# Causal and window masks of an attention kernel moved from VectorE to TensorE, and the down projection's copies out of PSUM moved to ScalarE

### What is the reference?

```python
xn = _layernorm(x, axis=-1)                       # x: 2 x 4096 x 2048, float32
# attention
q, k, v = (xn @ Wq), (xn @ Wk), (xn @ Wv)         # 16 heads of 128
scores = jnp.einsum('bqhd,bkhd->bhqk', q, k)
diff = pos[:, None] - pos[None, :]
mask = (diff < 0) | (diff >= 2048)
scores = jnp.where(mask[None, None], -jnp.inf, scores)
attn = jax.nn.softmax(scores / np.sqrt(128), axis=-1)
s = jnp.einsum('bhqk,bkhd->bqhd', attn, v).reshape(b, s, 2048) @ Wo
# feed-forward, hidden size 8192
xq = activation_quant(rms_norm(xn))
p = _silu(xq @ sign(W_g).T) * (xq @ sign(W_u).T)
g = _silu(p @ sign(W_d).T)
x = x + s * g
```

### What does the change do?

Where a step needs a triangle, TensorE adds a matrix of 0 and -1e9 to 128 columns of the scores in PSUM, by a matmul with the identity, in the same accumulation group and ahead of `exp`. VectorE's multiply by the triangle, its semaphore and the waits on it are left out. The copies of the finished down projection out of PSUM (`down_out`) are made by ScalarE, and stand in its queue at the same steps `i` at which they stood in VectorE's.

```diff
@@ -31,6 +31,7 @@
 LN_EPS = 1e-5
 RMS_EPS = 1e-8
 PAD_BIAS = -88.0
+MASK = -1.0e9
 
 
 P0 = 0
@@ -110,11 +111,6 @@
     if j < 16:
         return 0, 512
     return 128 * (j - 16), 512
-
-
-def masked_upto(g):
-    a, n = divmod(g, J)
-    return 8 * a + max(0, n - 11)
 
 
 def build_program():
@@ -237,7 +233,6 @@
         s_kv = [sem(f"s_kv{i}") for i in range(2)]
         s_s = sem("s_s")
         s_ex = sem("s_ex")
-        s_msk = sem("s_msk")
         s_den = sem("s_den")
         s_av = sem("s_av")
         s_dnm = sem("s_dnm")
@@ -383,18 +378,21 @@
                     pe.wait_ge(s_ex, g - 2)
                 kcol = kvq(h) + qb * 512 + 128 * j
                 qcol = kvq(h) + 6144 + qb * 512
-                pe.matmul(PS[g % 3][:, c0:c1], AR[:, kcol:kcol + 128],
-                          AR[:, qcol + c0:qcol + c1], start=True, stop=True).then_inc(s_s, 1)
+                ins = pe.matmul(PS[g % 3][:, c0:c1], AR[:, kcol:kcol + 128],
+                                AR[:, qcol + c0:qcol + c1], start=True, stop=(n < 12))
+                if n >= 12:
+                    lo = c1 - 128 if n < 16 else c0
+                    which = 0 if n < 16 else 128
+                    ins = pe.matmul(PS[g % 3][:, lo:lo + 128], ident[:], tri[:, which:which + 128],
+                                    start=False, stop=True)
+                ins.then_inc(s_s, 1)
 
             def attend(g):
                 a, n = divmod(g, J)
                 h, qb = divmod(a, QB)
                 j = ORDER[n]
                 c0, c1 = key_range(j)
-                if n >= 12:
-                    pe.wait_ge(s_msk, masked_upto(g))
-                else:
-                    pe.wait_ge(s_ex, g + 1)
+                pe.wait_ge(s_ex, g + 1)
                 if n == 0 and a >= 2:
                     pe.wait_ge(s_ctx, a - 1)
                 vcol = kvq(h) + 3072 + (qb * 4 + j) * 128
@@ -556,12 +554,6 @@
                 a, n = divmod(g, J)
                 c0, c1 = key_range(ORDER[n])
                 dve.wait_ge(s_ex, g + 1)
-                if n >= 12:
-                    lo = c1 - 128 if n < 16 else c0
-                    which = 0 if n < 16 else 128
-                    dve.tensor_tensor(ptile(g, lo, lo + 128), ptile(g, lo, lo + 128),
-                                      tri[:, which:which + 128], ALU.mult).then_inc(s_msk, 1)
-                    dve.wait_ge(s_msk, masked_upto(g))
                 if n == 0:
                     return
                 if n == 1:
@@ -583,21 +575,7 @@
                     dve.wait_ge(s_cst_o[a % 2], 16 * (a // 2))
                 dve.tensor_tensor(cstage(a), PS[3 + a % 2][:], rden, ALU.mult).then_inc(s_ctx, 1)
 
-            def down_out(db, qb):
-                if qb == 0:
-                    dve.wait_ge(s_dn0, db + 1)
-                    if db >= 2:
-                        dve.wait_ge(s_yst[db % 2], 16 * (db // 2))
-                else:
-                    dve.wait_ge(s_dc, 4 * (db + 1))
-                dve.tensor_copy(ystage(db)[:, qb * 512:(qb + 1) * 512],
-                                PS[6 + qb][:]).then_inc(s_yev, 1)
-
             for i in range(1024 + LAG):
-                if i < 1024 and i % FC == FC - 1:
-                    down_out(i // FC, 0)
-                if i >= LAG and (i - LAG) % FC == FC - 1:
-                    down_out((i - LAG) // FC, 1)
                 for g in range(steps_upto(i - 1), steps_upto(i)):
                     accumulate(g)
                     if g % J == 7 and g >= J:
@@ -702,8 +680,22 @@
                                bias=padb[:, qb * J + j:qb * J + j + 1],
                                scale=SCALE).then_inc(s_ex, 1)
 
+            def down_out(db, qb):
+                if qb == 0:
+                    act.wait_ge(s_dn0, db + 1)
+                    if db >= 2:
+                        act.wait_ge(s_yst[db % 2], 16 * (db // 2))
+                else:
+                    act.wait_ge(s_dc, 4 * (db + 1))
+                act.copy(ystage(db)[:, qb * 512:(qb + 1) * 512],
+                         PS[6 + qb][:]).then_inc(s_yev, 1)
+
             done = 4 + 2 * FC - 1
-            for i in range(1024):
+            for i in range(1024 + LAG):
+                if i < 1024 and i % FC == FC - 1:
+                    down_out(i // FC, 0)
+                if i >= LAG and (i - LAG) % FC == FC - 1:
+                    down_out((i - LAG) // FC, 1)
                 if i % 16 == 0:
                     while done < min(192, 128 + i // 16 + 4):
                         sign(done)
@@ -867,7 +859,7 @@
 
     p = np.arange(128)[:, None]
     jj = np.arange(128)[None, :]
-    tri = np.concatenate([(jj < p), (jj >= p)], axis=1).astype(np.float32).astype(BFNP)
+    tri = (np.concatenate([(jj >= p), (jj < p)], axis=1).astype(np.float32) * MASK).astype(BFNP)
     ident = np.eye(128, dtype=np.float32).astype(BFNP)
     ones = np.ones((128, 128), dtype=np.float32).astype(BFNP)
```

### What does the profiler show before the change?

The page is one execution under the profiler, slowest core; times in us unless marked ns, Lnnn a source line. Parts: engine busy times, 40 slices in busy tenths (PEclk is TensorE's granted clock), DMA queues, the critical chain, the costliest instruction groups (busy, mean ns, idle before and its releaser), DMA issues.

```text
span 2677.7 us, 35281 instructions; the slowest of 8 cores (2668.4 to 2677.7 us)
## 1 busy us (share of the span) xinstructions
PE 2518.9 (94%) x11827; PEld 1160.7 (43%) x12064; DVE 862.0 (32%) x1712; ACT 950.5 (35%) x1108; POOL 135.5 (5%) x260
## 2 busy tenths in 40 slices
PE   5888999999999999999999999999999988999979
PEld 2444444444444444444444444444444444444434
DVE  3434366212112110111010111015555555555423
ACT  3333001000001233333333333336667666667411
POOL 0000000000000000000000000000000000000000
PEclk9888999999999999999999999999999999999989
DMA  9333534522524244444444444453443434443499
GB/s 220 128 118 118 103 90 110 100 49 62 103 62 89 56 79 79 79 74 76 73 78 79 79 76 74 75 122 87 99 107 90 117 81 111 94 117 89 76 264 264
DMA packets 94829, 270.89 MB, mean 101 GB/s; under 512 B 8512, under 2 KB 41408, under 8 KB 90560
## 3 DMA queue, kind: packets, MB, share of 16 engines
q0 software_dynamic: 36864, 134.23, 30.9%
q1 hardware_dynamic: 53184, 100.83, 11.0%
q10 hardware_dynamic: 4608, 33.56, 3.7%
HBM read 352.47 MB, written 50.33 MB: 150 GB/s over the span
## 4 chain that ended last, share of the span: by engine, by line
PE 82%; DVE 7%; issue 5%; ACT 3%; DMA 2%; DVEq 0%; SPq 0%; ACTq 0%; another core or an unknown queue 0%
PE ps L345 16%; PE ps L305 16%; PE ps L353 16%; PE ps L294 11%; PE ps L368 10%; PE ps L445 4%; DVE AR L579 3%; PE ps L401 3%; PE ps L386 3%; ACT AR L701 2%; DVE AR L574 2%; DMA AR<-x_tm 1%; DVE bn L482 1%; PE ps L271 1%; DMA AR<-d_c 1%
## 5 line engine op out<-in xcount | busy, mean ns | idle before, releaser
L673 ACT ACTIVATE AR<-AR 128x2048 bf16<-128x2048 bf16 x192 | 366.0, 1907 | 845.4 <-DMA AR<-wg 635.5
L368 PE MATMUL ps<-AR 128*128 128x512 bf16 x1981 | 540.1, 381 | 26.6 <-DVE AR L593 23.0
L701 ACT ACTIVATE AR<-ps,padbt 128x512 bf16<-128x512 f32 (+3 forms) x640 | 389.1, 622 | 237.0 <-PE ps L386 121.4
L345 PE MATMUL ps<-AR 128*128 128x512 bf16 x2007 | 459.9, 379 | 3.2 <-DVE AR L474 1.0
L353 PE MATMUL ps<-AR 128*128 128x512 bf16 x2007 | 459.9, 379 | 2.2
L305 PE MATMUL ps<-AR 128*128 128x512 bf16 x2006 | 441.8, 379 | 2.2
L294 PE MATMUL ps<-AR 128*128 128x512 bf16 x1500 | 346.6, 390 | 4.0 <-issue 1.3
L551 DVE TENSOR_TENSOR AR<-ps,AR 128x512 bf16<-128x512 f32 x128 | 88.6, 692 | 796.7 <-ACT AR L689 503.9
L474 DVE CAST AR<-ps 128x512 bf16<-128x512 f32 x224 | 154.9, 691 | 523.2 <-PE ps L305 310.0
L345 PEld LDWEIGHTS ps<-AR 128*128 128x128 bf16 x2048 | 200.4, 98 | 242.9 <-issue 1.5
L353 PEld LDWEIGHTS ps<-AR 128*128 128x128 bf16 x2048 | 200.3, 98 | 241.7
(11 more groups left out here) (50 smaller groups left out, 747.4 us busy)
## 6 DMA issues: line engine op xcount, KB each, us to landing
AR<-x_tm ACTq DMA_DIRECT2D x32, 1024.0 KB, 5.8
AR<-wg POOLq DMA_DIRECT2D x64, 512.0 KB, 5.2
AR<-wu POOLq DMA_DIRECT2D x64, 512.0 KB, 5.5
AR<-wd POOLq DMA_DIRECT2D x64, 512.0 KB, 5.5
d_v<-AR SPq DMA_DIRECT2D x24, 512.0 KB, 3.2
d_k<-AR SPq DMA_DIRECT2D x24, 512.0 KB, 3.2
AR<-d_k SPq DMA_DIRECT2D x16, 768.0 KB, 5.5
AR<-d_v SPq DMA_DIRECT2D x16, 768.0 KB, 7.2
```

The source lines that it names most:

```text
L345: ins = pe.matmul(bg[:], ring(2 * hc)[:, k * 128:(k + 1) * 128], xq(k, qb * 512, 512), start=(k == 0), stop=(k == DC - 1))
L368: ins = pe.matmul(PS[6 + qb][:], ring(128 + m)[:, lo:lo + 128], pcol(hc, qb), start=(hc == 0), stop=(hc == FC - 1))
L673: act.sign(ring(n), ring(n)).then_inc(s_sgn, 1)
L701: act.activation(ptile(g, c0, c1), PS[g % 3][:, c0:c1], AF.Exp, bias=padb[:, qb * J + j:qb * J + j + 1], scale=SCALE).then_inc(s_ex, 1)
```

### How long did it take before?

| | |
|---|---|
| time, median of 3 runs | 2681.25 us (2679.08 to 2733.96) |
| time of the profiled execution | 2679.3 us |
| its span on the slowest core | 2677.7 us (all cores 2668.4 to 2677.7) |
| mean granted TensorE clock, all cores | 0.984 to 0.986 |
| busy: TensorE / VectorE / ScalarE | 2518.9 / 862.0 / 950.5 us |
| chain that ended last | TensorE 82%, VectorE 7%, issue 5%, ScalarE 3%, DMA 2% |
| the stage with attention and down projection | from about 1800 to 2570 us |

### What did the forecast say?

The prediction took TensorE to bound the stretch from 2100 to 2400 us, busy 274.50 of 300 us. Its terms, 15 - 20 - 8 - 5 + 6, summed to -12 us, so 2669 us, range 2650 to 2690 us.

### What happened to the run time?

Change in run time: -0.95%.

The changed kernel took 2655.7 us (median of 5 runs) against 2682.27 us before (median of 5 runs). The ratio is 0.9905, with a 95% interval of 0.9891 to 0.9919: 0.95% faster, about 25 us. The forecast was 2669 us with a range of 2650 to 2690 us, so the time lies in the range, and the gain is about twice the 12 us that were forecast.

The account below looks back on a forecast made before the run.

Parts of the forecast that it names:

- mask matmuls: On TensorE, 256 added matmuls of 128 columns at about 0.06 us each were to cost +15 us.
- waits for the multiplies: TensorE waits 22.9 us for VectorE's 256 multiplies; removing them was to save 20 us, as exponentials still need waiting for.
- waits for the copies: TensorE waits 23.0 us for 32 copies out of PSUM; moving them was to leave about 15 us, so -8 us.
- exponentials later: On ScalarE, each moved copy was to push the exponentials behind it, close to a sign operation: +6 us.
- TensorE's clock: After a long stall matmuls ran as at the 1.2 GHz level; fewer long stalls were to save about 5 us.
- The strongest way to be slower: Crowded ScalarE delays exponentials 1.5 us in each of 16 blocks, mask matmuls cost 0.11 us each: about 2700 us.

### Why was the prediction right in its direction and half too small in its size?

The forecast was 2669 us with a range of 2650 to 2690 us, 12 us less than before; the kernel took 2655.7 us, and 2682.27 us before.

**The main cause.** TensorE stood still behind VectorE's queue, and the change took out of that queue what TensorE waits for. Its waits in the stage fell from 23.0 us for the copies, 22.9 us for the multiplies and 5.9 us for the exponentials to 13.2, 0 and 7.3 us: 31.3 us less. The larger part came from the copies: moved to ScalarE alone they made the kernel 19.8 us faster (ratio 0.9926), the mask moved to TensorE alone 7.8 us (0.9971), both together 0.9905. What made the queue late was above all the reciprocal of 3351 ns: replaced by a copy of 684 ns in the kernel before, with masks and copies left in place (the output is then not normalized), it gave 26.7 us (2651.63 us, 0.9901), as much as the whole change. In the changed kernel the same replacement left the stage where it was, 722.7 against 722.9 us.

**The ledger.** From the first score matmul to the last down projection matmul the stage took 747.7 us before and 722.9 us after on the slowest cores, -24.8 us. Its parts:

| term | forecast | found | from |
|---|---|---|---|
| mask matmuls | +15 | +14.1 | 256 at 0.055 us in the trace |
| waits for the multiplies | -20 | -22.9 | waits of TensorE |
| waits for the copies | -8 | -9.8 | 23.0 to 13.2 us |
| exponentials later | +6 | +1.4 | 5.9 to 7.3 us |
| TensorE's clock | -5 | about -5 | granted clock by stretch, below |
| what a stall costs beyond its listed wait | not counted | about -4 | 68 stalls before, 44 after, 0.16 us each |
| sum | -12 | -26 | measured -24.8 |

The same ledger fits the two moves made alone: for the mask alone it gives -9.0 us (measured 747.7 to 739.1 us, -8.6), for the copies alone -21.5 us (747.7 to 726.8 us, -20.9). The last two terms are estimates from the trace, and no run changed either by itself.

Of the 14 us between the two sums 4.6 us lie in the exponentials, 4 in the stalls, 2.9 and 1.8 in the waits for multiplies and copies, and 0.9 in the mask matmuls. The 2.9 us are of the same kind as the 4.6: the forecast left them to the exponentials, for which TensorE would wait once the multiplies were gone.

**The mask matmuls: right.** The price by their columns, about 0.06 us each, was read from 128-column score matmuls. With the mask matmuls left out of the changed kernel the stage was 11.1 us shorter and the waits 2.5 us longer, 13.6 us together.

**The waits for the multiplies: right in what goes, incomplete in why they were there.** The forecast put them down to VectorE catching up after its reciprocal. That is a third: with the copies away from VectorE they fell from 22.9 to 15.6 us, with the copy of 684 ns in the reciprocal's place to 15.4 us, with both to 8.8 us. About another third stood behind the copies. The 8.8 us are what stays in this kernel when neither stands ahead; how they divide was not tried.

**The copies: right, with the reason.** The forecast kept 15 us of waits, since even a copy made by a free VectorE was waited for 0.73 us; they measured 13.2 us. With the short operation for the reciprocal and the copies left on VectorE they were waited for 12.6 us, so it wasn't ScalarE's quicker copy (583 ns on average against 690) that helped, but that no reciprocal stood ahead. The Trainium skill, page "TensorEngine Tiling (Array Packing)", section "PSUM Bottleneck", says that the copy out of PSUM may become the bottleneck once tiling has made TensorE faster, and advises to use both ScalarE and VectorE for it. This kernel isn't tiled in that way. Here TensorE waited 12.6 us for the copies on VectorE with the reciprocal replaced and 13.2 us on ScalarE; which engine takes them mattered only through what stood ahead. ScalarE's sign operations of 1.9 us did stand ahead of some: in the changed kernel one began at 2156.15 us, three exponentials followed, the copy began at 2159.77 us, and TensorE waited 0.65 us for it; no copy was waited for longer than 1.0 us.

**The term that was mis-sized most: ScalarE's later exponentials, +6 us.** The forecast feared that a copy beside a sign operation of 1903 ns would push the exponentials back. TensorE's waits for them grew by only 1.4 us, from 10 stalls to 15. ScalarE still sat idle for 198.4 us ahead of its exponentials (237.0 us before), so the 18.7 us of the 32 copies found room. The strongest way to be slower, 2700 us by exponentials 1.5 us late in each of 16 blocks and mask matmuls of 0.11 us, did not come: all waits for exponentials were 7.3 us, and a mask matmul took 0.055 us.

**The term that was left out: a stall costs more than its line says.** A matmul of 512 columns is shown 0.38 us long while the next starts after 0.22 us, so the profile counts a wait only from the modelled end. Before the stall listed with 0.73 us, three matmuls begin at 1883.05 us, 0.216 us apart, and the next one at 1884.59 us, 1.11 us after the third: 0.89 us were lost. That is 0.16 us more in this stall; taken for every stall, 24 stalls fewer are about 4 us, an estimate.

**The clock: right in size on the slowest core, and not the same on every core.** Of the seven stretches of 100 us between 1795 and 2495 us, two had a mean granted clock below 1.00 on the slowest core before, and one after (columns: stretch, length, TensorE busy, granted clock, DMA share, GB/s; the first two lines are before, the third after):

```profile
1795.00:1895.00 100.00, 90.67 (x408) 0.95 0.41 95
2095.00:2195.00 100.00, 90.72 (x420) 0.97 0.41 96
```

```profile
1795.00:1895.00 100.00, 95.33 (x468) 0.97 0.52 108
```

At the mean clock that is a loss of about 5 + 3 us against 3 us. The 3 us that both kernels have lie in the first 10 us of the stage, where the granted clock was 0.66 in both; the change does not touch them. What went are the falls to the 1.2 GHz level after two stalls behind the reciprocal. After the one of 4.19 us matmuls of 512 columns took 0.63 us instead of 0.38, and the stretch around it had a granted clock of 0.97 or 0.98 on all 8 cores before and 1.00 on all of them after; with 1.52 us in the same place they kept 0.38. After the one of 2.55 us, which has the same length on every core, the matmuls took 0.63 us on five cores and stayed at 0.38 us on the other three: on core 1, one of the three, the granted clock from 1875 to 1885 us was 1.00, where core 0 had 0.83. So this term differs from core to core, and the length of a stall alone did not decide it; what else did stays open.

### What carries over to other kernels?

When a busy engine waits for small operations of another engine, look at what stands ahead of them in that engine's queue: here one reciprocal per attention block, on an engine busy for 32% of the span, cost 26.7 us, and nothing once the waited-for work was elsewhere. Waits behind one queue don't add up move by move: the copies moved alone also took 7.3 of the 22.9 us of waits for the multiplies away, so moving the masks on top of them shortened the stage by only 3.9 us (726.8 to 722.9 us). Moving the work costs what it costs on its new engine (14.1 us of mask matmuls), so price the removal of the obstacle first: with the copies moved and a copy of 684 ns in the reciprocal's place, masks left on VectorE, the stage took 716.6 us against 722.9 us of the change; no shorter operation that still gives the reciprocal was tried.

### What was not expected of the hardware?

VectorE's reciprocal of 128x512 float32 from PSUM takes 3351 ns, where a copy of the same shape takes 684 ns, 4.9 times less. The Trainium skill, page "VectorE: DVE Perf Modes", section "Walkthrough: the 8-slice pipeline in each mode", says that reciprocal is an iterative divide with a repeat count of 8. The trace shows it far slower than a copy of the same shape, which fits that; the instruction took 4.9 times as long, so the count of 8 is not the ratio of the two times.

Waits behind a queue repeat: the 21 stalls for copies summed to 22.8 or 23.0 us on every one of the 8 cores in the profiled execution before, and the longest was 4.2 us on each, so they are set by the order of the program, and not by chance.
